# Two-layer transformer block: routing operations moved into the attention steps, value bias moved to VectorE's eviction, three orders of the chunk loop changed

### What is the reference?

```python
# layer 1, attention
v = heads(x @ Wv + bv)
scores = jnp.einsum('bhid,bhjd->bhij', q, k) / jnp.sqrt(jnp.float32(dk))
attn = jax.nn.softmax(scores + bias[None], axis=-1)
out = jnp.einsum('bhij,bhjd->bhid', attn, v)
...
# layer 1, routing: E = 16 experts in G = 4 groups, K = 4
logits = xf @ router_w.T
scores = jax.nn.sigmoid(logits)
sb = scores + correction_bias
grp_top = jax.lax.top_k(sb.reshape(S, G, EPG), PER_GROUP_K)[0]
group_scores = grp_top.sum(axis=-1)
_, group_idx = jax.lax.top_k(group_scores, TOPK_GROUP)
...
masked = jnp.where(score_mask > 0, sb, -jnp.inf)
_, topk_idx = jax.lax.top_k(masked, K)
w = jnp.take_along_axis(scores, topk_idx, axis=1)
w = w / (w.sum(axis=-1, keepdims=True) + 1e-20)
...
hw = h * combine.T[:, :, None]
routed = jnp.einsum('esh,ehc->sc', hw, down_w)
```

### Which lines change?

The routing becomes a generator (`route`): from step 8 on, VectorE issues one operation of it in each attention step, except where s % 16 is 1, 6, 7 or 14, and waits for it only ahead of the next one. Its buffers get addresses that the attention does not use. The selection's transposes go behind the last step, and its copy and store with them; the experts wait for the copy. The values' eviction goes from ScalarE (a copy) to VectorE (an addition of the bias, which is loaded in the chunk loop's last turns), GpSimd's 16 additions go, and the first `o_norm` waits for the loads of the residual alone. In the chunk loop, `kpn(t + 1)` goes ahead of `ctx(t, 2)` on TensorE, `lg_ev(t - 2)` ahead of `xn(t - 1)` on ScalarE, and `norm(t, 1)` ahead of `c3(t - 1, 1)` on VectorE.

```diff
@@ -294,18 +295,19 @@
         for t in range(NT):
             e.wait_ge(d_c3, 2 * t + 2)
             e.dma_start(out=x1_r[t], in_=xt[t % 3]).then_inc(x1_st[t % 3], 16)
+            if t == NT - 2:
+                e.wait_ge(g_c1, NT)
+                e.dma_start(out=bv1b, in_=rep("bv1")).then_inc(bv1_ld, 16)
             if t + 3 < NT:
                 e.wait_ge(a_xn, t + 1)
                 e.wait_ge(x1_st[t % 3], 16 * (t // 3 + 1))
                 e.dma_start(out=xt[t % 3], in_=x_r[t + 3]).then_inc(xt_ld[t % 3], 16)
 
-        e.wait_ge(a_xn, NT)
         for i in range(3):
             e.wait_ge(x1_st[i], 16 * (6 if i == 0 else 5))
+        e.wait_ge(g_xb, 2 * NT)
+        e.wait_ge(p_xt, 2 * NT)
         e.dma_start(out=cb16, in_=rep("corr_bias")).then_inc(cb_ld, 16)
-        e.wait_ge(p_xt, 2 * NT)
-        e.wait_ge(g_c1, NT)
-        e.dma_start(out=bv1b, in_=rep("bv1")).then_inc(bv1_ld, 16)
         e.wait_ge(rel_st, 16)
         ea = erel_d.ap()
...
@@ -325,9 +327,9 @@
                 e.wait_ge(a_sig, 1)
                 for t in range(NT):
                     e.dma_start(out=yacc[:, t, :], in_=x1_r[t]).then_inc(ya_ld, 16)
-                e.wait_ge(d_st1, 1)
-                e.dma_start(out=cmb_d.ap().rearrange("(k e) (t p) -> (e t) k p", k=2, p=128),
-                            in_=selT.rearrange("q (k p) -> q k p", k=2)).then_inc(cm_st, 16)
+        e.wait_ge(d_st1, 1)
+        e.dma_start(out=cmb_d.ap().rearrange("(k e) (t p) -> (e t) k p", k=2, p=128),
+                    in_=selT.rearrange("q (k p) -> q k p", k=2)).then_inc(cm_st, 16)
         for t in range(NT):
             e.wait_ge(d_dn, 2 * (5 * NT + t) + 2)
             e.dma_start(out=y_r[t], in_=yacc[:, t, :]).then_inc(y_st, 16)
...
@@ -352,18 +354,13 @@
             if hp == 1:
                 e.wait_ge(a_xn, NT)
                 e.wait_ge(p_lt, NT)
-                e.wait_ge(g_xb, 2 * NT)
+                e.wait_ge(d_v1, 32)
                 for i in range(3):
                     e.wait_ge(x1_st[i], 16 * (6 if i == 0 else 5))
             else:
                 e.wait_ge(p_kq, 8 * (hp - 1))
             e.dma_start(out=wkp[hp % 2], in_=wk1_r[hp]).then_inc(wk_ld[hp % 2], 16)
             e.dma_start(out=wqp[hp % 2], in_=wq1_r[hp]).then_inc(wq_ld[hp % 2], 16)
-            if hp == 1:
-                e.wait_ge(bv1_ld, 16)
-                e.wait_ge(ya_ld, 16 * NT)
-                for t in range(NT):
-                    e.tensor_tensor(yacc[:, t, :], yacc[:, t, :], bv1b, ALU.add).then_inc(g_yb, 1)
 
         e.wait_ge(d_ya, 32)
...
@@ -665,9 +662,9 @@
                 kv(t)
             if t >= 2:
                 xtr(t - 2, 1)
-            ctx(t, 2)
             if t < NT - 1:
                 kpn(t + 1)
+            ctx(t, 2)
             if t >= 2:
                 lg(t - 2)
...
@@ -752,12 +749,7 @@
         for i in range(8):
             for _ in kq(0, i):
                 pass
-        e.wait_ge(a_v1, 32)
-        e.wait_ge(d_sel, 1)
-        for j in range(2):
-            k = e.transpose(bank(0)[:, j * 128:(j + 1) * 128], selp[:, j * 128:(j + 1) * 128], ident_f32[:])
-        k.then_inc(p_st1, 1)
-        e.wait_ge(d_st1, 1)
+        e.wait_ge(d_v1, 32)
         qk(0)
         for s in range(512 + 2):
             hp = s // 64
@@ -780,12 +772,17 @@
                     next(fill)
             if s % 16 == 5 and s >= 16:
                 ot(s // 16 - 1)
+        e.wait_ge(a_ex, 512)
+        e.wait_ge(d_sel, 1)
+        for j in range(2):
+            k = e.transpose(bank(0)[:, j * 128:(j + 1) * 128], selp[:, j * 128:(j + 1) * 128], ident_f32[:])
+        k.then_inc(p_st1, 1)
         ot(31)
 
     def pe_moe(e):
-        e.wait_ge(a_ex, 512)
         e.wait_ge(d_oe, 32)
         e.wait_ge(d_ot, 32)
+        e.wait_ge(d_st1, 1)
         for G in range(6):
             for k in range(8):
...
@@ -951,37 +941,24 @@
                 xtr_ev(t - 2, 1)
             if t < NT - 1:
                 kpn_ev(t + 1)
+            if t >= 2:
+                lg_ev(t - 2)
             if t >= 1:
                 xn(t - 1)
-            if t >= 2:
-                lg_ev(t - 2)
-        v1_ev(0)
-        v1_ev(1)
         att_ev(NT - 1)
-        v1_ev(2)
-        v1_ev(3)
         xtr_ev(NT - 2, 0)
-        v1_ev(4)
         xtr_ev(NT - 2, 1)
-        v1_ev(5)
         lg_ev(NT - 2)
-        v1_ev(6)
-        v1_ev(7)
         xn(NT - 1)
-        for n in range(8, 12):
-            v1_ev(n)
         xtr_ev(NT - 1, 0)
-        v1_ev(12)
         xtr_ev(NT - 1, 1)
-        v1_ev(13)
         lg_ev(NT - 1)
-        for n in range(14, 32):
-            v1_ev(n)
 
     def act_l1(e, a, prev):
         e.wait_ge(d_lg, NT)
         e.activation(spl.rearrange("p (c x) -> p c x", c=8), logit, AF.Sigmoid).then_inc(a_sig, 1)
-        e.wait_ge(d_sel, 1)
+        for i in range(3):
+            e.wait_ge(x1_st[i], 16 * (6 if i == 0 else 5))
         for s in range(512):
             e.wait_ge(p_s, s + 1)
...
@@ -1167,20 +1146,38 @@
             if t:
                 c3(t - 1, 0)
             mask(t, 1)
+            norm(t, 1)
             if t:
                 c3(t - 1, 1)
-            norm(t, 1)
             if t:
                 stats(t - 1)
                 newton(t - 1)
             norm(t, 2)
+        def v1_ev(n):
+            t, hf = n // 2, n % 2
+            if n == 0:
+                e.wait_ge(bv1_ld, 16)
+            e.wait_ge(p_v1, n + 1)
+            e.tensor_tensor(v1h[:, t, hf * 8:(hf + 1) * 8, 0:64], bank(n % 4).rearrange("p (h w) -> p h w", w=64),
+                            bv1b[:, hf * 512:(hf + 1) * 512].rearrange("p (h w) -> p h w", w=64), ALU.add).then_inc(d_v1, 1)
+
+        v1_ev(0)
+        v1_ev(1)
         lgv(NT - 3)
+        v1_ev(2)
         c3(NT - 1, 0)
+        v1_ev(3)
         c3(NT - 1, 1)
         stats(NT - 1)
         newton(NT - 1)
+        for n in range(4, 12):
+            v1_ev(n)
         lgv(NT - 2)
+        for n in range(12, 17):
+            v1_ev(n)
         lgv(NT - 1)
+        for n in range(17, 32):
+            v1_ev(n)
...
+        own_r = [0]
+
+        def route():
+            for i in route_ops():
+                i.then_inc(rt, 1)
+                own_r[0] += 1
+                yield
+                e.wait_ge(rt, own_r[0])
+
         def tt(o, x, y_, op):
-            d(e.tensor_tensor(o, x, y_, op))
-            prev()
-
...
+            return e.tensor_tensor(o, x, y_, op)
+
+        def route_ops():
+            e.wait_ge(a_sig, 1)
+            e.wait_ge(cb_ld, 16)
+            yield tt(sbp.rearrange("p (x t) -> p x t", t=16), spl.rearrange("p (x t) -> p x t", t=16), bc(cb16, 2, 16), ALU.add)
+            yield tt(S1[:, :, 0:2, :], V[:, :, 0::2, :], V[:, :, 1::2, :], ALU.max)
+            yield tt(S2[:, :, 0:2, :], V[:, :, 0::2, :], V[:, :, 1::2, :], ALU.min)
...
+            yield e.memset(s2, 0.0)
+            for k in range(1, 16):
+                n = (16 - k) * 16
+                yield tt(s1[:, 0:n], sbp[:, 0:n], sbp[:, k * 16:256], ALU.is_ge)
+                yield tt(s2[:, k * 16:256], s2[:, k * 16:256], s1[:, 0:n], ALU.add)
+                yield tt(s1[:, 0:n], sbp[:, k * 16:256], sbp[:, 0:n], ALU.is_gt)
+                yield tt(s2[:, 0:n], s2[:, 0:n], s1[:, 0:n], ALU.add)
+            yield e.scalar_tensor_tensor(s1, s2, 4.0, spl, ALU.is_lt, ALU.mult)
...
+            yield e.reciprocal(ws, ws)
+            yield e.tensor_tensor(selp.rearrange("p (x t) -> p x t", t=16), s1.rearrange("p (x t) -> p x t", t=16),
+                                  bc(ws, 1, 16), ALU.mult)
...
@@ -1268,20 +1267,18 @@
             e.wait_ge(p_ot, w + 1)
             d(e.reciprocal(rc, o[:, :, 64]))
             prev()
-            if w == 0:
-                e.wait_ge(cm_st, 16)
             e.tensor_tensor(tm.rearrange("p (j w) -> p j w", w=64), o[:, :, 0:64], bc(rc, 2, 64), ALU.mult).then_inc(d_ot, 1)
             e.wait_ge(d_ot, w + 1)
-            if w < 4:
-                e.wait_ge(g_yb, 4 * w + 4)
+            if w == 0:
+                e.wait_ge(ya_ld, 16 * NT)
             ys = yacc[:, 4 * qb:4 * qb + 4, hp * 128:(hp + 1) * 128]
             e.tensor_tensor(ys, ys, tm.rearrange("p (q c) -> p q c", q=4), ALU.add).then_inc(d_ya, 1)
 
         e.wait_ge(b1_ld, 16)
         for i in range(8):
             kq_ev(0, i)
-        e.wait_ge(p_st1, 1)
-        e.tensor_copy(selT, bank(0)[:, 0:256]).then_inc(d_st1, 1)
+        routing = route()
+        routed = False
         for s in range(512):
             hp, qb, kc = s // 64, (s // 16) % 4, s % 16
             if s % 64 == 0:
@@ -1296,6 +1293,13 @@
                 o_ev(s // 16 - 1)
             if s % 16 == 6 and s >= 16:
                 o_norm(s // 16 - 1)
+            if s >= 8 and not routed and s % 16 not in (1, 6, 7, 14):
+                routed = next(routing, 0) == 0
+                if routed:
+                    e.tensor_copy(ws, ws).then_inc(d_sel, 1)
+        assert routed
+        e.wait_ge(p_st1, 1)
```

(50 more changed lines are left out.)

### Where does the old version spend its time?

How to read it: one execution, slowest core, us unless ns; L and a number is a source line. 1 busy time by engine, 2 the same in 40 slices (tenths; PEclk the granted TensorE clock), 3 DMA queues, 4 the chain that set the end, 5 groups by cost and what they waited for, 6 DMA issues and landing times.

```text
span 2502.4 us, 31812 instructions; the slowest of 8 cores (2486.9 to 2502.4 us)
## 1 busy us (share of the span) xinstructions
PE 2075.4 (83%) x10762; PEld 893.0 (36%) x10762; DVE 1134.4 (45%) x1916; ACT 837.2 (33%) x1022; POOL 238.0 (10%) x262
## 2 busy tenths in 40 slices
PE   0589778879369999999987999995797598779689
PEld 0244345544113333332223444442343243334234
DVE  4562456650577777777771131231232132223223
ACT  1125334433148888888881101100101000110110
POOL 1000133320060000000001000000000000000100
PEclk9999899999679999999998999997898899889889
DMA  7113422322132101110007323004222421231233
GB/s 179 45 34 48 72 68 69 96 58 59 56 118 45 42 1 42 42 42 34 1 1 101 51 34 59 1 1 67 34 34 34 64 38 25 44 45 23 41 52 135
DMA packets 99355, 127.38 MB, mean 51 GB/s; under 512 B 21888, under 2 KB 71680, under 8 KB 99072
## 3 DMA queue, kind: packets, MB, share of 16 engines
q0 software_dynamic: 82192, 63.19, 17.7%
q1 hardware_dynamic: 17008, 62.16, 7.0%
HBM read 171.47 MB, written 17.05 MB: 75 GB/s over the span
## 4 chain that ended last, share of the span: by engine, by line
PE 68%; ACT 8%; DVE 8%; DMA 8%; issue 5%; POOL 2%; SPq 1%; DVEq 0%; ACTq 0%; POOLq 0%
PE ps L801 28%; PE ps L813 13%; ACT arena L989 8%; PE ps L737 5%; DMA arena<-up_w 4%; PE ps L487 4%; PE ps L726 3%; PE ps L712 3%; PE ps L464 2%; PE ps L638 2%; DMA arena<-x 2%; PE ps L588 2%; PE ps L600 2%; DVE arena L1261 2%; DVE arena L1292 1%
## 5 line engine op out<-in xcount | busy, mean ns | idle before, releaser
L801 PE MATMUL ps<-arena 128*128 128x512 bf16 x3072 | 692.8, 390 | 162.4 <-DMA arena<-up_w 146.6
L989 ACT ACTIVATE arena<-ps 128x1024 bf16<-128x1024 f32 x512 | 510.0, 1027 | 122.0 <-PE ps L726 107.4
L801 PEld LDWEIGHTS ps<-arena 128*128 128x128 bf16 x3072 | 306.3, 100 | 547.7 <-issue 203.6
L879 ACT ACTIVATE arena<-ps 128x512 bf16<-128x512 f32 x192 | 114.8, 598 | 994.1 <-PE ps L801 994.1
L1292 DVE TENSOR_TENSOR arena<-arena 128x1024 bf16<-128x1024 bf16 x512 | 366.1, 732 | 140.3 <-ACT arena L989 139.1
L737 PE MATMUL ps<-arena 128*65 128x512 bf16 x1024 | 321.4, 396 | 60.3 <-DVE arena L1261 37.1
L813 PE MATMUL ps<-arena 128*128 128x512 bf16 x1536 | 332.5, 379 | 0.0
L1316 DVE TENSOR_TENSOR arena<-arena,ps 128x512 bf16<-128x512 bf16 x128 | 88.1, 688 | 462.0 <-PE ps L801 462.0
L1329 DVE TENSOR_TENSOR arena<-arena,ps 128x512 f32<-128x512 f32 x192 | 132.2, 688 | 197.3 <-PE ps L813 197.3
L813 PEld LDWEIGHTS ps<-arena 128*128 128x128 bf16 x1536 | 150.3, 98 | 181.2
L726 PE MATMUL ps<-arena 64*128 64x512 bf16 x1024 | 201.9, 391 | 11.4 <-DVE arena L1253 8.0
(11 more groups left out here) (143 smaller groups left out, 1508.4 us busy)
## 6 DMA issues: line engine op xcount, KB each, us to landing
arena<-x SPq DMA_DIRECT2D x32, 512.0 KB, 4.6
arena<-erel_d SPq DMA_DIRECT2D x16, 992.0 KB, 8.0
x_d<-arena SPq DMA_DIRECT2D x16, 512.0 KB, 2.8
arena<-x_d SPq DMA_DIRECT2D x16, 512.0 KB, 13.5
arena<-cmb_d POOLq DMA_DIRECT2D x16, 512.0 KB, 5.2
arena<-gate_w POOLq DMA_DIRECT2D x16, 512.0 KB, 7.6
arena<-up_w POOLq DMA_DIRECT2D x16, 512.0 KB, 9.4
arena<-down_w POOLq DMA_DIRECT2D x16, 512.0 KB, 11.0
```

Source lines behind the costliest of these rows:

```text
L801: m = e.matmul(bank(2 * (i % 3) + which), w[:, ci, (k % 2) * 128:(k % 2 + 1) * 128], xnT[:, ci, tb * 512:(tb + 1) * 512], start=(ci == 0), ...
L879: e.activation(sg[i % 4], bank(2 * (i % 3)), AF.Silu).then_inc(a_si, 1)
L989: e.activation(attn[s % 4], ps[:, (s % 2) * 1024:(s % 2) * 1024 + 1024], AF.Exp).then_inc(a_ex, 1)
```

### How fast was the old version?

| | before |
|---|---|
| time, median of 3 runs | 2508.09 us |
| the three runs | 2785.3, 2502.64, 2508.09 us |
| profiled execution: time | 2503.98 us |
| profiled execution: span of its slowest core | 2502.4 us |
| spans of the 8 cores | 2486.9 to 2502.4 us |
| TensorE busy | 2075.4 us (83%) |
| VectorE busy | 1134.4 us (45%) |
| ScalarE busy | 837.2 us (33%) |
| GpSimd busy | 238.0 us (10%) |

### Faster or slower?

The edit saved 2.4% of the run time.

The changed kernel takes 2445.77 us (median of 4 runs; the kernel before took 2506.58 us beside it). The ratio is 0.9755, with a 95% interval of 0.9725 to 0.9784: 2.5% faster, 61 us. Runs in which a part of the chip showed a lower clock than the rest count in no ratio here, though the median times include them.

What follows compares the result with a forecast made beforehand. Two stretches were held by something other than matmuls (routing, GpSimd's additions), one by short waits between engines (chunk loop). Gains 39 + 25 + 10, less 3 for routing in steps and 1 for transposes, gave 70 us: 2438 us, 2410 to 2466.

Steps and rivals of the forecast that it cites:

- The routing, forecast as 39 us: First key/query projection: the serial routing's pause, lower clock, and selection's transposes and copy leave the path, about 39 us.
- The transposes' term: Ahead of the first score matmul: the selection's transposes and copy cost 1.4 us, which leave the path.
- The pause and the lower clock: First key/query projection: TensorE stops 35.75 us; 48 later matmuls take 274 ns against 226 ns, another 2 us.
- Placing the routing in the steps: Some hundred attention steps: one routing operation of about 0.3 us each roughly fills VectorE's free time; charged 3 us.
- What the forecast feared most: VectorE limits a hundred attention steps, 1.0 us more each, chunk loop gains nothing: 37 us loss, 2545 us; chance slower 0.01.
- GpSimd's additions, forecast as 25 us: Attention steps beside sixteen bias additions: 13 exponentials in 40 us against 34 at the later rate; 21 steps, 25 us gained.
- The wait for the residual's loads: First head pair's output: the wait stays but ends about when that output needs the loads; nothing charged.
- the chunk loop, forecast at 0.7 us: New orders fill or shorten TensorE's waits, part reappearing at the next wait; 0.7 us in each of 15 chunks, 10 us.
- The two waits that the forecast named: Chunk loop: TensorE waits 0.84 us per chunk for the second normalisation and about 1 us for the logits' copy.

Runs made afterwards that it cites:

- the short additions: Kernel before with GpSimd's additions as 32 of 128x512, on columns 512 to 1023 alone, nobody waiting for them while they run: 2503.32 us, ratio 0.9977.

### Why was the prediction right, and which of its steps were not?

**The main cause.** Two stalls left the path of TensorE and ScalarE: the serial routing chain ahead of the first key/query eviction, and GpSimd's sixteen additions beside the first attention steps. With the routing alone put back to a serial chain, the changed kernel took 2481.58 us (ratio to before 0.9889 instead of 0.9755, 34 us more); with the bias moved into the eviction and the additions removed, and nothing else changed, the kernel before came down to 2473.85 us, by 31 us. The sum, 65 us, agrees with the measured 61 us (2506.58 to 2445.77 us) within the intervals, each of which is 8 to 15 us wide.

**The routing, forecast as 39 us, was right as a sum and wrongly split.** The stretch from the first key/query matmul to the first score matmul fell by 38.9 us, from 53.9 to 15.0 us. The forecast put down 35.75 us to the chain, 2 us to the lower clock and 1.4 us to the selection's transposes and copy. The transposes' term was the mis-sized one: they were worth 0.2 us. With them gone and the routing serial the stretch was 51.1 us, with them in place (the kernel before with only the values' part of the change) 51.3 us. The 1.4 us were there in the trace, but without the transposes the first score matmul still waits 1.0 us for the last eviction. In their place 2.6 us came from another part of the change: before, the sigmoid stood behind 32 copies of values in ScalarE's program, and the routing started 2.7 us into the projection; with the values evicted on VectorE it starts 0.9 us into it. These 1.9 us are most of the 2.6 us; the rest was not traced. The pause and the lower clock were priced about right: with the routing put back they measured 34.30 us and 1.4 us (48 matmuls of 252 ns, where the changed kernel's take 222 ns).

**Placing the routing in the steps, forecast at 3 us, costs 0.8 us or nothing.** The steps took 608.9 us with it and 608.1 us with the routing put back ahead of them, and the cores differ by more than that. While the routing ran, 51 exponentials were done in 60 us, the 1.18 us a step of the stretch behind it. VectorE had 0.28 us free per step, most routing operations take 0.17 to 0.43 us, and each is waited for only in the next step, so the chain's latency is hidden. What the forecast feared most, a hundred steps each longer by 1 us, did not appear.

**GpSimd's additions, forecast as 25 us, cost 26.3 us.** By so much the attention steps shrink when the values' part alone is put into the kernel before (632.3 to 606.0 us). The forecast read its 25 us off a count (13 exponentials in 40 us against 34) and named no mechanism; the size came out right, and the runs showed the mechanism. With the additions kept, at the same length, but nobody waiting for them, the steps took 627.7 us: 4.6 us are the outputs' waits, and 21.7 us are additions getting in the way of VectorE's products. While additions follow each other, one product passes for each addition, every 2.75 us, although a product alone takes 0.69 us and an addition alone 2.3 us; with additions half as long one passes every 1.67 us. So a busy VectorE gets about one turn per instruction of GpSimd, and what counts is the length of GpSimd's instruction. This agrees with the Trainium skill, "SBUF — State Buffer", section "Who interferes with whom": a VectorE instruction with two inputs in SBUF contends with a GpSimd instruction that reads SBUF, and by its section "SBUF: two separate sides" the pair of ports is locked for a whole instruction and not shared. The evictions of queries and keys, whose large input lies in PSUM, are not slowed: they take 0.74 us while the additions run, and 0.75 us when none runs. The wait for the residual's loads, for which the forecast put nothing down, was 4.11 us on the slowest core after the change and 2.7 to 4.7 us over the cores.

**The step that failed: the chunk loop, forecast at 0.7 us in each of 15 chunks, 10 us in all.** The loop fell by 2.4 us (266.5 to 264.1 us), and by the same with the three orders alone. The two waits that the forecast named did go. But the next one behind them was almost as long as either: TensorE waits 12.2 us over 13 chunks for the third normalisation, which stands behind the statistics of the chunk before in VectorE's program, and 7.5 us for the copy of the transposed input. The forecast allowed for "part" of the gain to come back; most of it did. The test is the kernel with the three orders alone and that one normalisation moved ahead of the statistics too: the wait is gone, and the loop takes 253.1 us, 11 us less. The nine intervals in the middle of the loop, which no late load disturbs, were 15.3 us on average before and 15.0 us with the three orders, 0.3 us less instead of the forecast 0.7 us; with the fourth move they are 14.6 us on every core, and the 0.7 us are reached. The rest of the 11 us comes mostly from the loop's two ends. The 7.6 us that the three orders did not bring are nearly the whole distance between the forecast 2438 us and the measured 2445.77 us.

**What stays open.** The changed kernel's attention steps are 2.9 us longer than with the values' part alone (608.9 against 606.0 us). That this is the forecast 3 us for the routing is chance: with the routing put back 2.1 us of it remain. Of these, 1.2 us lie in the last 61 steps, long behind the routing: with the routing put back they take 66.0 us, and with the values' part alone 64.8 us (medians of the cores). In the last 64 to 66 us of the steps the granted clock is 0.97 on all eight cores of the changed kernel, and on seven with the routing put back, where the kernel before has 0.99 to 1.00. What lowers it there was not tried. The 1.9 us more in the values' stage (66.3 to 68.2 us) also appear with the three orders alone (68.0 us), where ScalarE still evicts; the cores spread from 66 to 69 us in most kernels, and I did not separate it. The 2 us more ahead of the experts lie inside a spread of 5 to 8 us.

### What carries over to other kernels?

An addition on GpSimd whose operands lie in SBUF is not free work beside VectorE's products of two SBUF tiles: here one product passed per GpSimd instruction, so count the instructions, and fold the addition into an eviction from PSUM where there is one. A long chain of small dependent operations can be hidden by issuing one per step and waiting for it only ahead of the next, as long as the engine has that much idle time in a step. When a wait is taken out of a loop, look in the same list of waits for the next one on the same engine before pricing the first: here a fourth move took 11 us off the loop where the three that were made had brought 2.4 us.

### What did the runs show of the hardware?

VectorE and GpSimd, both with work that reads SBUF twice, take turns. By the starts of instructions, additions of 128x1024 follow each other every 2.30 us alone (704.98 and 707.28 us in the kernel before), products every 0.60 us (727.70 and 728.30 us with the short additions), and together one of each takes 2.75 us, a little less than the 2.90 us of the two one after the other. With additions of 128x512 (1.22 us alone) a pair takes 1.67 us, against 1.82 us one after the other. Why both pairs come out 0.15 us short of the sum was not tried. The turns are not quite strict: on the slowest core, with the short additions, one of the 32 additions let two products pass and shows 2.37 us. I had expected VectorE's products to be as slow beside short additions as beside long ones, and they were not: 1.5 us against 2.7 us.
